# A recommendation tower on one core: tiles staggered by 41 and 30 units, score rows read from PSUM, other plan weights

**Profile.** The page is one execution under the profiler, slowest core; times in us unless marked ns, Lnnn a source line. Parts: engine busy times, 40 slices in busy tenths (PEclk is TensorE's granted clock), DMA queues, the critical chain, the costliest instruction groups (busy, mean ns, idle before and its releaser), DMA issues.

```text
span 1938.8 us, 26152 instructions
## 1 busy us (share of the span) xinstructions
PE 1699.2 (88%) x7184; PEld 1249.8 (64%) x7184; DVE 1707.3 (88%) x5958; ACT 1005.3 (52%) x3077; POOL 498.9 (26%) x405
## 2 busy tenths in 40 slices
PE   2278899999999999999999999999989999988411
PEld 1145567777777777777777777777767777755211
DVE  4888998978999899998999999899977798766897
ACT  2567495585456644666545665476434545445100
POOL 6786614816700134100382018300000000000000
PEclk9589899999999999999999999999999999999855
DMA  8349855755997799977789667966499899999992
GB/s 241 105 127 333 317 198 175 242 168 166 360 346 285 267 338 364 345 270 279 249 300 404 242 227 237 398 252 258 147 418 365 340 392 381 354 362 383 387 392 110
DMA packets 96956, 558.51 MB, mean 288 GB/s; under 512 B 16465, under 2 KB 16612, under 8 KB 71212
## 3 DMA queue, kind: packets, MB, share of 16 engines
q1 hardware_dynamic: 77515, 495.17, 68.0%
q0 software_dynamic: 19280, 61.67, 10.2%
q10 hardware_dynamic: 16, 0.00, 0.0%
HBM read 556.78 MB, written 0.00 MB: 287 GB/s over the span
## 4 chain that ended last, share of the span: by engine, by line
PE 73%; DVE 12%; DMA 7%; POOL 4%; issue 3%; ACT 1%; SPq 0%; DVEq 0%; POOLq 0%; ACTq 0%
PE acc L818 64%; DVE junk L537 7%; DMA w_sb<-in_w 6%; DVE qa L580 4%; POOL x L489 4%; PE coarse L681 3%; DVE prod L619 1%; PE heads L805 1%; PE acc L712 1%; PE acc L739 1%; PE misc L746 1%; ACT abs_junk L929 1%; PE misc L695 1%; PE acc L726 1%; PE acc L727 1%
## 5 line engine op out<-in xcount | busy, mean ns | idle before, releaser
L818 PE MATMUL acc<-w_sb,prod 128*128 128x300 f32 (+1 forms) x5680 | 1528.9, 419 | 57.5 <-DMA w_sb<-in_w 30.3
L818 PEld LDWEIGHTS acc<-w_sb,prod 128*128 128x128 f32 (+1 forms) x5680 | 1042.7, 191 | 401.6 <-issue 47.6
L985 ACT ACTIVATE prod<-prod,g_all 128x256 f32<-128x256 f32 (+4 forms) x1595 | 682.1, 473 | 381.0 <-DVE prod L619 378.9
L489 POOL DMA_INDIRECT x<-in_tbl,ids_sb x376 | 458.0, 1218 | 728.1 <-DVE qa L580 613.5
L619 DVE TENSOR_TENSOR prod<-fine,coarse 128x1280 f32<-128x1280 f32 (+4 forms) x319 | 424.1, 1334 | 129.7 <-PE coarse L681 125.8
L537 DVE SCALAR_TENSOR_TENSOR junk<-lab,out 128x300 f32<-128x300 f32 x1056 | 424.6, 465 | 19.3 <-DMA lab<-in_labels 19.1
L537 DVE SCALAR_TENSOR_TENSOR junk<-x,score_u 128x300 f32<-128x300 f32 x752 | 303.5, 467 | 11.3 <-DMA x<-in_tbl,ids_sb 11.2
L580 DVE SCALAR_TENSOR_TENSOR qa<-x,ex,qa 128x300 f32<-128x300 f32 x674 | 303.0, 520 | 0.0
L537 DVE SCALAR_TENSOR_TENSOR junk<-x,out 128x300 f32<-128x300 f32 x544 | 216.3, 464 | 0.0
L929 ACT ACTIVATE abs_junk<-x 128x300 bf16<-128x300 f32 x376 | 165.0, 439 | 14.1 <-DMA x<-in_tbl,ids_sb 13.6
L875 ACT ACTIVATE fine<-misc 128x512 f32<-128x512 f32 (+6 forms) x66 | 32.5, 492 | 179.1 <-PE misc L695 115.5
(11 more groups left out here) (83 smaller groups left out, 560.7 us busy)
## 6 DMA issues: line engine op xcount, KB each, us to landing
w_sb<-in_w SPq DMA_DIRECT2D x319, 750.0 KB, 5.3
lab<-in_labels SPq DMA_DIRECT2D x132, 1200.0 KB, 8.0
x<-in_labels SPq DMA_DIRECT2D x68, 1200.0 KB, 8.7
x<-in_tbl,ids_sb POOLq DMA_INDIRECT x376, 4.8
prod<-in_v_i SPq DMA_DIRECT2D x1, 710.0 KB
prod<-in_v_j SPq DMA_DIRECT2D x1, 710.0 KB
w_sb<-in_w SPq DMA_DIRECT2D x1, 703.1 KB
top_sb<-in_top SPq DMA_DIRECT2D x1, 512.0 KB
```

The lines of the kernel that those rows point to most:

```text
L489: pool.indirect_dma_start(out=row_of(t, n), out_offset=None, in_=tables[n], in_offset=bass.IndirectOffsetOnAxis(ap=ids_sb[:, t, n:n + 1], ...
L818: last = pe.matmul(acc[:, t % 3, 0:EMB], prod[0:rows, u % RING, m, t % 2 * P:(t % 2 + 1) * P], w7_sb[0:rows, u % RING, m * EMB:(m + 1) * EMB],
L985: act.activation(chunk, chunk, ACT.Copy, scale=g_all[0:rows, pair:pair + 1]).then_inc(chunk_ready, 1)
```

**Starting point.**

| | us |
|---|---|
| median of 3 runs (lowest to highest) | 1945.36 (1945.17 to 1946.49) |
| the profiled execution: its time / its span | 1940.58 / 1938.8 |
| TensorE matmul busy | 1699.2 (88%) |
| VectorE busy | 1707.3 (88%) |
| ScalarE busy | 1005.3 (52%) |
| GpSimd busy | 498.9 (26%) |
| HBM read | 556.78 MB, 287 GB/s over the span |

**Computes.**

```python
e = stack([tbl_f[ids[:, f]] for f in range(50)], axis=1)     # (1024, 50, 300)
mask = sign(sum(abs(e), axis=2))
def attn_pool(x, w_a, b_a, w_b):
    score = exp((x @ w_a + b_a) @ w_b)
    score = where(mask == 0, PAD, score)
    p = softmax(score, axis=1)
    return einsum('bne,bn->be', x, p[..., 0])
q1 = attn_pool(e, w1, b1, w2); q2 = attn_pool(e, w3, b3, w4)
h = concat([q1, q2]) @ w5 + b5                               # (1024, 300)
f6 = h @ w6 + b6
iu, ju = triu_indices(300, k=1)                              # 44850 pairs
g = (v @ v.T)[iu, ju]
cross = h[:, iu] * h[:, ju] * g
f7 = cross @ w7 + b7                                         # w7: (44850, 300)
out8 = concat([f6, f7]) @ w8 + b8
z = einsum('bu,bku->bk', out8, label_embedding)              # (1024, 200, 300)
y = three-layer top network on concat([z, dense_ctx])        # (1024, 1)
```

**Patch.** The parts of a tile are ordered anew: 30, 1, 10 and 30 units in four parts, where it was 30, 5, 30, 1 and 5 in five. The odd tile starts 41 units after the even one. There are then 325 units: 41 with one tile, 243 with two, 41 with one. Gathers are counted in groups of 5 fields instead of 10. In the plan the dots of the next tile may be taken between the weighted sums of the present one, for which `absum` and `score` have two copies; the weights differ, and the wanted number of slabs grows by 0.75 a unit, where it was 172 over 241 units, or 0.71. The score rows read the folded score vectors from the PSUM tensor `heads`, where they were computed, and no longer from their SBUF copy `score_u`; the sums that used `heads` in the first tile go to two banks of `acc`.

```diff
-PARTS = [(0, COARSE, 0), (3, 5, 0), (1, COARSE, 0), (2, 1, 0), (3, 5, 5)]
-PART_AT = [0, 30, 35, 65, 66]
+PARTS = [(0, COARSE), (2, 1), (3, COARSE // 3), (1, COARSE)]
+PART_AT = [0, 30, 31, 41]
...
-STAGGER = PART_AT[2]
+STAGGER = PART_AT[3]
...
-FG = 10
+FG = 5
 NFG = FIELDS // FG
-HALF = FG
-HALVES = 2 * NFG
+HALF = 2 * FG
+HALVES = NFG
...
-COST = {"dots": 39, "wsums": 46, "slab": 32, "mask": 15, "normalise": 10, "pooled": 10}
-CROSS, UNIT, GATHER, LOAD_W7, LOAD_SLAB = (0, 7, 14), (0, 28, 55), 145, 20, 33
-FIRST_CROSS, GATHERED = 120, -350
+COST = {"dots": 40, "wsums": 45, "slab": 32, "mask": 15, "normalise": 8, "pooled": 9}
+CROSS, UNIT, GATHER, LOAD_W7, LOAD_SLAB = (0, 8, 14), (0, 29, 57), 70, 20, 33
+FIRST_CROSS, GATHERED, FIRST_GATHER, PACE = 85, -410, 63, 75
...
-    pool = [item for t in range(1, TILES) for item in pool_items(t)]
+    dots = [("dots", t, h) for t in range(1, TILES) for h in range(HALVES)]
+    rest = [item for t in range(1, TILES) for item in
+            [("mask", t, 0), ("normalise", t, 0)] + [("wsums", t, h) for h in range(HALVES)] + [("pooled", t, 0)]]
...
+        if dots and dots[0][1] <= rest[0][1] + 1:
+            when = landed.get(dots[0][1:], 1e9)
+            if dots[0][1] == rest[0][1] or at > now and when <= now:
+                item, at = dots[0], when
...
-        wanted = max(0, (u - UNITS - 4) * 172 // (TOTAL - UNITS - 7))
+        wanted = max(0, (u - UNITS - 4) * PACE // 100)
...
-        absum = sb("absum", [P, FIELDS])
+        absum = sb("absum", [P, 2, FIELDS])
-        score = sb("score", [P, 2, FIELDS])
+        score = sb("score", [P, 2, 2, FIELDS])
...
             def dots(t, half):
-                if half % 2 == 0:
-                    dve.wait_ge(gathered[t % 2][half // 2], gathers(t))
+                dve.wait_ge(gathered[t % 2][half], gathers(t))
                 for i in range(HALF):
                     n, head = (half * HALF + i) // 2, i % 2
-                    row(ROWS_BEFORE["dots", t, half] + i, row_of(t, n), score_u[:, head, 0:EMB],
-                        score[:, head, n:n + 1])
+                    row(ROWS_BEFORE["dots", t, half] + i, row_of(t, n), heads[:, head, 0:EMB],
+                        score[:, t % 2, head, n:n + 1])
...
-                pe.matmul(heads[:, head, 0:EMB], diag[:, k % DIAGS, :], x[:, n, :],
+                pe.matmul(acc[:, 1 + head, 0:EMB], diag[:, k % DIAGS, :], x[:, n, :],
```

More of the change, by code:

```diff
@@ L26 @@
 LEFT = EMB - 2 * P - THIRD
-PARTS = [(0, COARSE, 0), (3, 5, 0), (1, COARSE, 0), (2, 1, 0), (3, 5, 5)]
-PART_AT = [0, 30, 35, 65, 66]
+PARTS = [(0, COARSE), (2, 1), (3, COARSE // 3), (1, COARSE)]
+PART_AT = [0, 30, 31, 41]
 PHASE_ROWS = [P, P, COARSE * LEFT, 3 * THIRD]
-UNITS = sum(n for _, n, _ in PARTS)
+UNITS = sum(n for _, n in PARTS)
 CHUNKS = UNITS * FINE
-STAGGER = PART_AT[2]
+STAGGER = PART_AT[3]
 STARTS = [UNITS * (t // 2) + STAGGER * (t % 2) for t in range(TILES)]
@@ L64 @@
 CHAIN = 8
-HEAD_ABS = FG
+HEAD_ABS = 2 * FG
 def active(u):
@@ L82, in phase_of @@
 def phase_of(u):
-    phase, _, first = PARTS[part_of(u)]
-    return phase, u % UNITS - PART_AT[part_of(u)] + first
+    return PARTS[part_of(u)][0], u % UNITS - PART_AT[part_of(u)]
 def rows_of(u):
@@ L113, in wsums_before @@
     return t * 2 * FIELDS - (FIELDS if t else 0)
-COST = {"dots": 39, "wsums": 46, "slab": 32, "mask": 15, "normalise": 10, "pooled": 10}
-CROSS, UNIT, GATHER, LOAD_W7, LOAD_SLAB = (0, 7, 14), (0, 28, 55), 145, 20, 33
-FIRST_CROSS, GATHERED = 120, -350
-def pool_items(t):
-    return ([("dots", t, h) for h in range(HALVES)] + [("mask", t, 0), ("normalise", t, 0)]
-            + [("wsums", t, h) for h in range(HALVES)] + [("pooled", t, 0)])
+COST = {"dots": 40, "wsums": 45, "slab": 32, "mask": 15, "normalise": 8, "pooled": 9}
+CROSS, UNIT, GATHER, LOAD_W7, LOAD_SLAB = (0, 8, 14), (0, 29, 57), 70, 20, 33
+FIRST_CROSS, GATHERED, FIRST_GATHER, PACE = 85, -410, 63, 75
 def plan():
@@ L132, in plan @@
     pool_ticks, loads = {}, [(0, "w7", u) for u in range(RING)]
-    pool = [item for t in range(1, TILES) for item in pool_items(t)]
+    dots = [("dots", t, h) for t in range(1, TILES) for h in range(HALVES)]
+    rest = [item for t in range(1, TILES) for item in
+            [("mask", t, 0), ("normalise", t, 0)] + [("wsums", t, h) for h in range(HALVES)] + [("pooled", t, 0)]]
     slabs = [("slab", t, s) for t in range(TILES) for s in range(SLABS)]
-    now = c = npool = abs_tick = mask_at = normalise_at = 0
+    now = c = abs_tick = normalise_at = 0
+    mask_at = {}
     begun, ended = {}, {-1: FIRST_CROSS, -2: 0, -3: 0}
@@ L138, in plan @@
     gather_end = GATHERED
-    for t, j in [(1, j) for j in range(NFG)] + [(2, 0), (2, 1)]:
-        gather_end += 125
+    for t, j in [(1, j) for j in range(NFG)] + [(2, j) for j in range(LAB_FIELDS // FG)]:
+        gather_end += FIRST_GATHER
         landed[t, j] = gather_end + 20
@@ L153, in plan @@
             due = FIRST_CROSS if c < 2 else begun[c - 2] + 0.45 * UNIT[len(active(c - 2))]
-            held = npool < len(pool) and c > STARTS[pool[npool][1]] - 8
+            held = bool(rest) and c > STARTS[rest[0][1]] - 8
             if now >= due and not held:
@@ L164, in plan @@
         item, at = None, 1e9
[L165 to L168, removed]
+        if rest:
+            item, at = rest[0], 0
+            kind, t, h = item
+            if (kind == "mask" and u < mask_at.get(t, 1e9) or kind == "normalise" and u < normalise_at
                     or kind == "pooled" and t > 1 and u < STARTS[t - 1] - 4):
                 at = due
+        if dots and dots[0][1] <= rest[0][1] + 1:
+            when = landed.get(dots[0][1:], 1e9)
+            if dots[0][1] == rest[0][1] or at > now and when <= now:
+                item, at = dots[0], when
         slab, slab_at = None, 1e9
@@ L181, in plan @@
                 slab_at = max(slab_at, due)
-        wanted = max(0, (u - UNITS - 4) * 172 // (TOTAL - UNITS - 7))
+        wanted = max(0, (u - UNITS - 4) * PACE // 100)
         urgent = False
         if item:
-            left = sum(COST[kind] for kind, t, _ in pool[npool:] if t == item[1])
-            urgent = held or left > (STARTS[item[1]] - 9 - u) * (UNIT[2] - CROSS[2]) * 0.8
+            left = sum(COST[kind] for kind, t, _ in dots + rest if t == rest[0][1])
+            urgent = held or left > (STARTS[rest[0][1]] - 9 - u) * (UNIT[2] - CROSS[2]) * 0.8
         if item and at <= now and (urgent or nslab >= wanted or slab_at > now):
@@ L199, in plan @@
             continue
[L200 to L203, removed]
+        if kind == "dots":
+            dots.pop(0)
+            for n in range(h * FG, (h + 1) * FG):
                 if t > 1 or n >= HEAD_ABS:
                     abs_tick = max(abs_tick + 1, (u + 1) * FINE)
[L206 to L209, removed]
+                    pool_ticks.setdefault(abs_tick, []).append(("abs", t, n))
+            if h == HALVES - 1:
+                pool_ticks.setdefault((u + 1) * FINE + 1, []).append(("exp_scores", t, 0))
+                mask_at[t] = max(u + 1, abs_tick // FINE + 1)
+            continue
+        rest.pop(0)
+        assert u <= STARTS[t] - 8, (item, u)
         if kind == "mask":
@@ L214, in plan @@
             weighed[t, h] = now
-            if h % 2 and t + 1 < TILES and (t + 1, h // 2) not in landed:
+            if t + 1 < TILES and (t + 1, h) not in landed:
                 gather_end = max(gather_end, now) + GATHER
-                landed[t + 1, h // 2] = gather_end + 25
+                landed[t + 1, h] = gather_end + 25
         if kind == "pooled" and t == TILES - 1:
@@ L502, in _ @@
                     used = (n // FG + 1) * FG
-                    pool.wait_ge(wsum_done, used)
-                    pool.wait_ge(diag_used, used)
+                    pool.wait_ge(wsum_done, (used + 1) // 2 * 2)
+                    pool.wait_ge(diag_used, used // 2 * 2)
                 gather(1, n)
@@ L552, in mask @@
                 dve.wait_ge(abs_done, FIELDS * (t + 1))
-                dve.tensor_scalar(empty[:], absum[:], 0.0, None, ALU.is_equal).then_inc(chain, 1)
+                dve.tensor_scalar(empty[:], absum[:, t % 2, :], 0.0, None, ALU.is_equal).then_inc(chain, 1)
                 dve.wait_ge(exp1_done, 2 * (t + 1))
@@ L557, in mask @@
                 for head in range(2):
-                    dve.copy_predicated(score[:, head, :], empty[:], pads[:]).then_inc(chain, 1)
+                    dve.copy_predicated(score[:, t % 2, head, :], empty[:], pads[:]).then_inc(chain, 1)
                 then(t, 4)
-                dve.tensor_reduce(top, score[:], AX_X, ALU.max).then_inc(chain, 1)
+                dve.tensor_reduce(top, score[:, t % 2], AX_X, ALU.max).then_inc(chain, 1)
                 then(t, 5)
@@ L604, in pooled_with @@
                 dve.tensor_tensor(q[:].rearrange("p (h e) -> p h e", h=2),
-                                  qa[:, 0], heads[:, :, 0:EMB], ALU.add).then_inc(q_ready, 1)
```

(7 more changed lines are left out.)

**Predicted.** The prediction took TensorE to bound the middle, with VectorE close behind, and transfers to bound the end. Its terms, 16 + 8 + 5 - 12 = 17 us off 1945, gave 1928 us, range 1908 to 1950 us.

**After the run.** Change in run time: -0.32%.

The changed kernel takes 1938.84 us in the median of 15 runs, the kernel before 1945.26 us in the median of 16: a ratio of 0.9968, with a 95% interval of 0.9956 to 0.9979. It is faster, by 6.4 us or 0.3%, where 17 were forecast. The profiled execution has a span of 1936.5 us, where before it was 1938.8.

What follows compares the result with a forecast made beforehand.

Steps and rivals of the forecast that it cites:

- Six two-tile units become single ones, so the end is reached 16 us sooner: Either end: 6 fewer two-tile units at 5.27 us, 6 more single ones at 2.64; last tile alone 16 us sooner.
- The pace of slabs only fills VectorE's gaps: VectorE: the pace of slabs and the finer groups only fill its gaps; no term in the sum.
- A view of VectorE's spare time: Middle: VectorE, busy 187.87 us of 200, has only about 12 us to spare.
- Window sets, 8 us: TensorE: about three sets of fine windows fewer, each 10 transposes of 274 ns, taking 8 us off.
- The start, 5 us: Start: second tile's pooling has more time; some 5 of 26.7 us of TensorE's waits for ScalarE's products come back.
- The last stretch, 12 us more: Last stretch: six more slices of 750 KB, 4.6 MB at 385 GB/s, add 12 us, all on the path.
- Score rows from PSUM: VectorE: score rows read from PSUM taken as equally long, with no term in the sum.
- the way to 1965 us: Bound stretch: PSUM rows costing 60 ns more add 42 us over 700 rows, TensorE waits; slower by over 0.2%: 17%.

**Why the prediction was wrong.**

The prediction had the sign right and the size wrong: 17 us off were forecast, with 1908 to 1950 us as the range, and 6.4 us were measured (1938.84 against 1945.26 us, ratio 0.9968).

**The main cause.** The kernel is faster because its plan takes more slabs ahead of the last unit: 27 are left behind it, where it was 39, and the stretch after the last unit shrinks from 126.1 to 98.9 us. With only the two old weights for a unit put back, 42 are left and the kernel takes 1952.4 us, 13.6 more. The gain is small because most of this, and of a lead of 27.6 us at unit 112, is given back: units 112 to 284, the long stretch with two tiles, take 1010.0 us for 985.3, and the last stretch with a single tile, from unit 284 on, takes 161.6 us for 133.8. Some 17 us of the latter are six more units (with the new parts and stagger alone it took 150.5 us). In the middle 15.0 us, and in the last stretch 8.4 us, are more time in which TensorE is idle, nearly all of it because a w7 slice comes late. With half of the slab bytes left out of the changed kernel, and VectorE's work and all orders the same, these stretches take 983.9 and 135.3 us and the kernel 1879.0 us, so the transfers make those waits. The kernel before was not run with fewer slab bytes.

**"Six two-tile units become single ones, so the end is reached 16 us sooner": the step that failed first.** It counts only the half of a move. The matmuls are the same 5680; six units' worth of one tile's work moves from in front of unit 41 to behind unit 284, where the prediction charged transfers alone (12 us). It also took a single-tile unit as half of 5.27 us, or 2.64; in the kernel before one came every 3.7 us at the start and every 3.8 us in the last stretch. With the new stagger and parts alone, the kernel before took 1965.5 us, 19.8 more: unit 284 began 7.1 us sooner, six slabs fewer had been taken by then (137 for 143), and the rest took 27.0 us more. With the old stagger put back into the changed kernel it took 1935.6 us, no more than the changed one. The new parts and stagger carry none of the gain.

**"The pace of slabs only fills VectorE's gaps": this step failed too, and it is the largest miss.** The sum had unit 284 begin 16 + 8 + 5 = 29 us sooner; it began 3.0 us sooner (1675.9 for 1678.9 us), although the kernel was 27.6 us ahead at unit 112. Of the 24.7 us given back, 15.0 are idle time of TensorE (22.9 for 7.9), 5.2 are products that run slower (their matmuls take up 880.0 us for 874.8; the granted clock of the stretch is 0.99 for 1.00, and it is at the lower of its two levels, 1.2 GHz, for 13.7 us of it where it was 6.8, in spells at or behind a stall) and 4.5 is other TensorE work, of which there is less before unit 112 and after unit 284. The slabs' pace is not the whole of it: the new parts and stagger alone made the stretch 12.2 us longer (997.5 us) although 5 slabs fewer were taken in it, and the other changes with the old parts and stagger made it 23.0 us longer (1008.3 us). How the two add up to 24.7 stays open. VectorE's load is not what holds it: with 104 us of score rows taken away the stretch still took 1009.0 us. Nor is it the order of the queue: with the slices put ahead of the slabs it took 1007.8 us, and the waits for slices, 22.2 us, became 7.9 for slices and 10.4 for products, as VectorE waited for slabs instead. Only fewer bytes removed them: with half the slab bytes 2.8 us are idle and the products take up 874.6 us, while the other TensorE work stays (106.4 us, for 107.1 in the changed kernel). A view of VectorE's spare time missed this: the average transfer rate of 314 GB/s in this stretch hides two spells of 30 us, at 409 and 404 GB/s, in which TensorE is busy for 25 us only. It is not the rate by itself: both kernels have spells at 415 to 419 GB/s with hardly a wait. In the two that hurt GpSimd gathers the next tile's rows at the same time. The 409 GB/s are close to the 425 GB/s or so that the Trainium skill gives for a core that streams alone (HBM Reference, "Specifications (TRN2)"). The Trainium skill says too that transfers run on the same 16 DMA engines whichever engine issues them (DMA: Bandwidth & Descriptors, "Issuing engines are not separate DMA queues"); the trace agrees, with slabs and slices issued by SyncE and gathers by GpSimd, and a DMA share of 1.02 in those 30 us.

**Window sets, 8 us: the mechanism right, the size off.** From the first unit to the end of the last, TensorE's work beside the w7 products took up 169.5 us and takes up 165.7 now: 3.8 us. The profile has 40 transposes for fine windows fewer (80 for 120), where the prediction counted 30. The transposes were priced by the duration of one, 274 ns, but two that follow each other take 0.38 us from the first start to the last end, so they start 0.11 us apart. 40 times that is 4.4 us. (The row that the prediction read its 274 ns from is of the coarse windows' transposes; those of the fine windows last as long, 273 ns.)

**The start, 5 us: right in direction, under-sized.** The prediction gave the second tile's pooling more time and expected 5 of the 26.7 us of waits for scaled products back. That holds: from 80 to 420 us these waits are 10.0 us now, and with the new parts and stagger alone 15.9 us. But slices came late instead: three slabs are issued together ahead of the slice for unit 36, which makes TensorE wait 8.1 us. Units 0 to 41 took 12.9 us less in all (11.6 us with the new parts and stagger alone), and with the slab bytes halved 10.3 less again (139.3 us for 149.6). The prediction had nothing for a gain ahead of the first unit, which begins 9.6 us sooner (121.8 for 131.4 us). With the new parts and stagger alone it still began at 131.4 us, and with the old ones put back into the changed kernel at 121.6, so this comes from the rest of the change.

**The last stretch, 12 us more: this term missed as well.** From unit 284 to the end it took 260.6 us for 259.9, so 0.7 us more. There are six units more, but seven slabs fewer to take (150 had been taken at unit 284, where it was 143). With the new parts and stagger alone, and 137 slabs taken, it took 27.0 us more. Not all of those seven slabs came back: VectorE cannot take a slab of the last tile before that tile's last unit, and it sat idle for 12.7 us before the first of them. Transfers ran at 278 GB/s from 1800 to 1850 us.

**Score rows from PSUM.** The prediction took them as equally long and named 60 ns more a row as the way to 1965 us. Adjoining rows start 387 ns apart from PSUM and 397 ns from SBUF (means in the two traces), so PSUM is 10 ns shorter, and with SBUF put back the kernel took 1940.7 us, within its interval the same. The Trainium skill's table in VectorE: DVE Perf Modes (section on the TRN2 errata) gives a fixed part of 120 cycles with a PSUM source and 58 with SBUF; by that a row would be some 65 ns longer, an estimate from that page. The trace does not agree for this instruction with one operand in PSUM and one in SBUF, and the trace decides.

**What to carry to other kernels.**

When a schedule is rearranged and the work stays the same, price both ends of the move. Ask of each stretch what is left to do behind it: here 12 slabs fewer after the last unit were worth 27 us, while reaching the last stretch 7.1 us sooner with six slabs fewer done made the kernel 19.8 us slower. And where streams of transfers coincide, look at rate and waits together in windows of a few units: a mean of 314 GB/s contained stalls at 409 GB/s, which here neither a new order nor a lighter VectorE removed.

**What the runs showed that was not expected.**

Sorting the w7 slices 6 us earlier in the fixed order of transfers, a change of one line, made the kernel 12 us faster than the changed one (1926.9 us for 1938.8), but not where it was meant to: 7.8 us came from the last single-tile stretch (161.6 to 153.8 us), 2.7 from the first 41 units and only 2.2 from the middle. VectorE rows with one operand in PSUM followed each other 10 ns faster than with both in SBUF.
